# Maxima of a narrow cross attention in four row groups, in the banks of its scores

## What was changed

TensorE's eight maxima matmuls use row groups of 32 rows and write the four banks of `scores`; VectorE takes all eight maxima in one instruction. The maxima of a visit are written when its exponentials are done, and the next visit's scores wait until VectorE has read them. The order inside a visit changes on TensorE (projections, maxima, then the pooling of the same visit instead of the one before) and on VectorE (context split, pooled sums, maxima, shift). Keys, values and shift rows get PSUM banks of their own. ScalarE's order stays. Cut to its core:

```diff
         Q = ps("scores", [P, PAIRS, 2, KD, P])
-        M = ps("maxima", [P, 2, HALF])
-        KV = ps("kv", [P, 2, 2 * P])
+        S = ps("shift_rows", [P, KD, P])
+        K = ps("k", [P, KD, 2 * P])
+        V = ps("v", [P, 2, HD])
...
                 def project_keys(i, c, v, ahead):
...
-                    at_least(pe, v_out, p)
+                    at_least(pe, k_out, p * 2)
...
                 def project_values(i, c, v, ahead):
...
-                    pe.wait_ge(k_out, p * 2 + 2)
+                    at_least(pe, v_out, p)
...
-                def max_part(i, c, v, ahead, half):
+                def maxima(i, c, v, ahead):
...
-                    use_maxima(i, c, v, f"m{half}")
+                    pe.wait_ge(kb_ready, p + 1)
+                    pe.wait_ge(qb_ready, i * 2 + (k + 1))
+                    if c >= 0:
+                        pe.wait_ge(exp_done, tiles_done(i, c, v))
+                    else:
+                        at_least(pe, m_free, p)
                     width = 2 * P if n_tiles(v, ahead) == 2 else LAST_TILE
-                    for j in range(4):
-                        last = nc.tensor.matmul(M[:, j // 2, j % 2 * 2 * P:j % 2 * 2 * P + width],
-                                                qb[:, k % 2, (half * 4 + j) * P:(half * 4 + j + 1) * P],
-                                                kb[:, (v + ahead) % VISITS, half, 0:width], start=True, stop=True)
+                    for ch in range(KD):
+                        for r in range(PAIRS):
+                            rows, pair_at = slice(r * 32, (r + 1) * 32), (ch * PAIRS + r) * P
+                            last = nc.tensor.matmul(Q[:, r, ch, :, :].rearrange("p c n -> p (c n)")[:, 0:width],
+                                                    qb[rows, k % 2, pair_at:pair_at + P],
+                                                    kb[rows, (v + ahead) % VISITS, ch, 0:width], start=True, stop=True)
                     last.then_inc(m_full, 1)
 
                 def scores(i, c, v):
...
-                    if c or v:
+                    if exists(c, v, 7):
+                        pe.wait_ge(m_free, visit(i, c, v, 8))
+                    else:
                         pe.wait_ge(exp_done, tiles_done(i, c, v, 1))
...
                 def body(i, c, v):
                     if c >= 0:
                         scores(i, c, v)
-                        if c or v:
-                            pool_values(i, c, v, 1)
+                    project_values(i, c, v, 9)
+                    project_keys(i, c, v, 10)
+                    maxima(i, c, v, 8)
+                    if c >= 0:
+                        pool_values(i, c, v, 0)
                     if v == 6 and -1 <= c < BATCH - 1:
                         shift_rows(i, c, v)
-                    project_values(i, c, v, 9)
-                    max_part(i, c, v, 8, 0)
-                    project_keys(i, c, v, 10)
-                    max_part(i, c, v, 8, 1)
...
                 # VectorE
-                def max_part(i, c, v, ahead, half):
+                def max_part(i, c, v, ahead):
...
-                    nc.vector.tensor_reduce(mx[:, half * 4:half * 4 + 4, (v + ahead) % VISITS],
-                                            M[:, :, :].rearrange("p x (y n) -> p (x y) n", y=2)[:, :, 0:width],
+                    nc.vector.tensor_reduce(mx[:, :, (v + ahead) % VISITS].rearrange("p (c r) -> p r c", r=PAIRS),
+                                            Q[:, :, :, :, :].rearrange("p r o c n -> p r o (c n)")[:, :, :, 0:width],
                                             AX.X, ALU.max).then_inc(m_free, 1)
...
                 def body(i, c, v):
+                    split_context(i, c, v, 11)
                     if v == 0 and c >= 1:
                         take_pooled(i, c - 1)
-                    if v == 6 and -1 <= c < BATCH - 1:
-                        shift_out(i, c, v)
-                    max_part(i, c, v, 8, 0)
-                    split_context(i, c, v, 11)
-                    max_part(i, c, v, 8, 1)
+                    max_part(i, c, v, 8)
                     if v == 5 and -1 <= c < BATCH - 1:
                         max_all(i, c, v)
+                    if v == 6 and -1 <= c < BATCH - 1:
+                        shift_out(i, c)
```

More of the change, by code:

```diff
@@ L863, in _ @@
                 invert_sums(LAST, 1)
[L866 to L874, removed]
 def narrow_cross_attention_blocks(nc, m, d, t):
@@ L935, in narrow_cross_attention_blocks @@
         m_full, m_free = sem("m_full"), sem("m_free")
+        s_full, s_free = sem("s_full"), sem("s_free")
         max_ready, sh_ready = sem("max_ready"), sem("sh_ready")
@@ L982, in at_least @@
                 eng.wait_ge(s, n)
[L984 to L992, removed]
         with engines_block(nc, m) as block:
@@ L1050, in _ @@
                 pe.wait_ge(set_up, 4)
-                def use_maxima(i, *key):
-                    at_least(pe, m_free, uses(i, *key))
                 def project_keys(i, c, v, ahead):
@@ L1064, in project_keys @@
                         cols = slice(ch * P, (ch + 1) * P)
-                        out = KV[:, ch, 0:o * P].rearrange("p (o n) -> p o n", o=o)
+                        out = K[:, ch, 0:o * P].rearrange("p (o n) -> p o n", o=o)
                         for x, (a, y) in enumerate(((wH[:, 0, cols], cH), (wL[:, 0, cols], cH), (wH[:, 0, cols], cL),
@@ L1080, in project_values @@
                                                     (cHL, wH[:, 1, cols]), (cHL, wL[:, 1, cols]))):
-                            last = nc.tensor.matmul(KV[:, o, :], a[:, o, :], y, start=(x == 0), stop=(x == 4))
+                            last = nc.tensor.matmul(V[:, o, :], a[:, o, :], y, start=(x == 0), stop=(x == 4))
                     last.then_inc(v_projected, 1)
-                def max_part(i, c, v, ahead, half):
+                def maxima(i, c, v, ahead):
                     if not exists(c, v, ahead):
@@ L1088, in max_part @@
                     p, k = visit(i, c, v, ahead), (c * VISITS + v + ahead) // VISITS
-                    if half == 0:
-                        pe.wait_ge(kb_ready, p + 1)
-                        pe.wait_ge(qb_ready, i * 2 + (k + 1))
-                    use_maxima(i, c, v, f"m{half}")
-                    width = 2 * P if n_tiles(v, ahead) == 2 else LAST_TILE
-                    for j in range(4):
-                        last = nc.tensor.matmul(M[:, j // 2, j % 2 * 2 * P:j % 2 * 2 * P + width],
-                                                qb[:, k % 2, (half * 4 + j) * P:(half * 4 + j + 1) * P],
-                                                kb[:, (v + ahead) % VISITS, half, 0:width], start=True, stop=True)
+                    pe.wait_ge(kb_ready, p + 1)
[4 more added lines that the diff above has]
+                        at_least(pe, m_free, p)
+                    width = 2 * P if n_tiles(v, ahead) == 2 else LAST_TILE
+                    for ch in range(KD):
[4 more added lines that the diff above has]
+                                                    kb[rows, (v + ahead) % VISITS, ch, 0:width], start=True, stop=True)
                     last.then_inc(m_full, 1)
@@ L1146, in shift_rows @@
                     pe.wait_ge(max_ready, i * 2 + (c + 2))
-                    use_maxima(i, c, v, "shift")
+                    at_least(pe, s_free, i * 2 + (c + 1))
                     for ch in range(KD):
                         for r in range(PAIRS):
-                            last = nc.tensor.matmul(M[r * 32:(r + 1) * 32, 0, ch * P:(ch + 1) * P], nm[:, ch * PAIRS + r, :],
+                            last = nc.tensor.matmul(S[r * 32:(r + 1) * 32, ch, :], nm[:, ch * PAIRS + r, :],
                                                     m.ident[:, :], start=True, stop=True)
-                    last.then_inc(m_full, 1)
+                    last.then_inc(s_full, 1)
                 project_keys(0, -2, 5, 9)
@@ L1158, in body @@
                         scores(i, c, v)
-                        if c or v:
-                            pool_values(i, c, v, 1)
+                    project_values(i, c, v, 9)
[3 more added lines that the diff above has]
+                        pool_values(i, c, v, 0)
                     if v == 6 and -1 <= c < BATCH - 1:
                         shift_rows(i, c, v)
-                    project_values(i, c, v, 9)
-                    max_part(i, c, v, 8, 0)
-                    project_keys(i, c, v, 10)
-                    max_part(i, c, v, 8, 1)
                 each_visit(pe, body)
-                pool_values(0, BATCH, 0, 1)
             @block.scalar
@@ L1191, in keys_out @@
                     for ch in range(KD):
-                        nc.scalar.activation(kf[:, s, ch, 0:n], KV[:, ch, 0:n], ACT.Identity,
+                        nc.scalar.activation(kf[:, s, ch, 0:n], K[:, ch, 0:n], ACT.Identity,
                                              bias=biases[:, 0, ch:ch + 1]).then_inc(k_out, 1)
@@ L1201, in values_out @@
```

(19 more changed lines are left out.)

## The computation

```python
def _L3_xattn_ref(x, context, w_q, b_q, w_k, b_k, w_v, b_v, w_o, b_o):
    ...
    q = x @ w_q + b_q
    k = context @ w_k + b_k
    v = context @ w_v + b_v
    q = q.reshape(B, Lq, N_HEADS, HEAD)
    k = k.reshape(B, -1, N_HEADS, HEAD)
    v = v.reshape(B, -1, N_HEADS, HEAD)
    scale = 1.0 / np.sqrt(HEAD).astype(np.float32)
    scores = jnp.einsum('bqhd,bkhd->bhqk', q, k) * scale
    weights = jax.nn.softmax(scores, axis=-1)
    out = jnp.einsum('bhqk,bkhd->bqhd', weights, v).reshape(B, Lq, D)
    return out @ w_o + b_o
...
x = x + _L2_xattn_ref(_layernorm(x, axis=-1), ctx_768, ...)
x = x + _L3_xattn_ref(_layernorm(x, axis=-1), ctx_768, ...)
```

## The kernel as it stood

| | |
|---|---|
| time, median of 3 (lowest to highest) | 6056.78 us (6052.53 to 6067.14) |
| profiled execution's own time | 6063.47 us, span 6061.8 us |
| busy in the span: PE, DVE, ACT | 85%, 55%, 41% |
| PE busy from 4600 to 4900 us, in the second block | 275.93 of 300 us, clock 0.98 |
| maximum over 128x1024 elements, and over 128x260 | 1.23 us, 0.43 us |
| scores of two tiles from 3403.24 us, at full clock | 2.0 us to the next matmul |
| scores of two tiles from 3421.24 us, just behind 2.96 us without a TensorE instruction | 3.6 us to the next matmul |

### Profiler output for the unedited kernel

The page is one execution under the profiler, slowest core; times in us unless marked ns, Lnnn a source line. Parts: engine busy times, 40 slices in busy tenths (PEclk is TensorE's granted clock), DMA queues, the critical chain, the costliest instruction groups (busy, mean ns, idle before and its releaser), DMA issues. The chain is left out here.

```text
span 6061.8 us, 130783 instructions
## 1 busy us (share of the span) xinstructions
PE 5137.5 (85%) x50736; PEld 4092.1 (68%) x50736; DVE 3331.0 (55%) x5892; ACT 2513.3 (41%) x4608; POOL 1086.7 (18%) x709
## 2 busy tenths in 40 slices
PE   7999999999644799998789999977898999807999
PEld 4767777776422677776467887856687878706888
DVE  4777777776456444443344444435644444395666
ACT  3545554554212344443335555533355555403333
POOL 2343333333323000000200000012100000002222
PEclk9999999999866899999889999988899999958999
DMA  1111111111000000000011111100111111001111
GB/s 61 42 42 40 42 42 40 41 44 34 11 13 15 35 19 24 25 25 23 18 38 33 34 33 31 35 10 27 44 34 32 33 32 33 15 2 35 47 47 46
DMA packets 116691, 193.45 MB, mean 32 GB/s; under 512 B 13586, under 2 KB 95129, under 8 KB 113178
## 3 DMA queue, kind: packets, MB, share of 16 engines
q1 hardware_dynamic: 112442, 176.22, 9.7%
q0 software_dynamic: 3808, 10.45, 1.0%
HBM read 196.04 MB, written 1.05 MB: 33 GB/s over the span
## 5 line engine op out<-in xcount | busy, mean ns | idle before, releaser
L1247 DVE TENSOR_REDUCE b_max_parts<-b_maxima 128x4 f32<-128x1024 f32 (+1 forms) x448 | 498.2, 1112 | 748.3 <-PE b_maxima L1095 743.6
L540 POOL TENSOR_TENSOR b_e_sum<-b_e_sum,b_e 128x1024 f32<-128x1024 f32 (+1 forms) x176 | 422.3, 2400 | 762.7 <-ACT b_e L742 762.7
L1216 ACT ACTIVATE b_e<-b_scores 128x1024 f32<-128x1024 f32 (+1 forms) x416 | 404.8, 1021 | 322.0 <-PE b_scores L1116 322.0
L841 DVE TENSOR_TENSOR b_eL<-b_e,b_eH 128x1024 fp32r<-128x1024 f32 (+1 forms) x208 | 465.7, 2239 | 124.1 <-ACT b_eH L745 123.1
L742 ACT ACTIVATE b_e<-b_pair 128x1024 f32<-128x1024 f32 (+1 forms) x208 | 213.1, 1025 | 451.0 <-PE b_pair L605 451.0
L1112 PE MATMUL b_scores<-b_q_of_pair,b_keys 32*128 32x128 f32 x6656 | 366.9, 289 | 38.6 <-issue 35.1
L605 PE MATMUL b_pair<-b_qH,b_kHX 128*128 128x512 f32 (+1 forms) x832 | 351.3, 422 | 19.8 <-issue 15.7
L794 DVE TENSOR_REDUCE b_max_parts<-b_pair 128x1 f32<-128x1024 f32 (+1 forms) x256 | 252.3, 988 | 188.0 <-PE b_pair L579 188.0
L1116 PE MATMUL b_scores<-b_shift,b_ones_mat 32*128 32x128 f32 x6656 | 344.8, 277 | 0.0
L1136 PE MATMUL b_acc<-b_e,b_values 128*32 128x128 f32 x6656 | 341.5, 278 | 0.0
L1068 PE MATMUL b_kv<-b_cX,b_w_hi 128*128 128x256 f32 (+1 forms) x896 | 261.7, 303 | 88.8 <-ACT b_values L1202 66.7
(11 more groups left out here) (473 smaller groups left out, 14104.8 us busy)
## 6 DMA issues: line engine op xcount, KB each, us to landing
b_raw<-in_ctx_tiles_dram SPq DMA_DIRECT2D x192, 256.0 KB, 2.8
b_raw<-in_ctx_tiles_dram SPq DMA_DIRECT2D x208, 224.0 KB, 2.5
b_w<-in_l_experts_dram SPq DMA_DIRECT2D x64, 384.0 KB, 3.0
b_ctx_tok<-in_ctok_dram SPq DMA_DIRECT2D x17, 1254.5 KB, 5.4
b_ctx_bf<-in_ctxT_dram POOLq DMA_DIRECT2D x17, 400.2 KB, 4.8
b_w<-in_i_experts_dram SPq DMA_DIRECT2D x17, 384.0 KB, 3.0
b_raw<-in_ctx_tiles_dram SPq DMA_DIRECT2D x32, 128.0 KB, 2.7
b_ctx_bf<-in_ctxT_dram POOLq DMA_DIRECT2D x17, 200.1 KB, 5.5
```

The source lines that it names most:

```text
L540: nc.gpsimd.tensor_tensor(es[0:KT[n], u, :], es[0:KT[n], u, :], e[0:KT[n], s, :], ALU.add).then_inc(es_added, 1)
L841: nc.vector.tensor_tensor(eL[r, s, :], e[r, s, :], eH[r, s, :].bitcast(F32), ALU.subtract).then_inc(eL_ready, 1)
L1216: nc.scalar.activation(e[0:n, s, o, :].rearrange("p (c r n) -> p r c n", c=KD, r=PAIRS), Q[0:n, :, o, :, :], ACT.Exp).then_inc(exp_done, 1)
L1247: nc.vector.tensor_reduce(mx[:, half * 4:half * 4 + 4, (v + ahead) % VISITS], M[:, :, :].rearrange("p x (y n) -> p (x y) n", y=2)[:, :, 0: ...
```

## Expected

A ring of waits through the scores' banks, not TensorE, sets the pace. Per block 14 batches times 6.6 us, plus 4 and 11, less 11, about 90; 180 for both, giving 6,230 us, 8 in 10 between 6,150 and 6,320.

## On the chip

The edit cost 3.9% of the run time.

| | before | after |
|---|---|---|
| time, median (lowest to highest) | 6058.44 us (6052.53 to 6067.14) | 6298.2 us (6290.91 to 6308.84) |
| ratio, 95% interval | | 1.039 [1.0377, 1.0404] |
| span of the profiled execution | 6061.8 us | 6307.2 us |
| first to last exponential, layer 2 | 855.9 us | 989.5 us |
| first to last exponential, layer 3 | 865.6 us | 1004.1 us |

The change makes the kernel 240 us slower. All of it lies in the two narrow cross attentions: they became 133.6 and 138.5 us longer from first to last exponential, and their lead-ins (the work before the first exponential) gave back 16.8 and about 10.6 us (the first exponentials come that much earlier, measured from the start in the first block and from the last exponential of the first block in the second). These add up to the 245 us between the two spans.

What follows compares the result with a forecast made beforehand.

Steps and rivals of the forecast that it cites:

- The ring's length: Middle visit of either narrow cross attention: waits from scores through ScalarE and VectorE back to scores take 8.4 us, against 7.85 before.
- The saving on TensorE: Maxima matmuls in a visit: two rounds of four at once instead of two times four, about 0.65 us less TensorE work.
- the end of the waits between keys and values: TensorE in a visit: the two keys/values waits of about 0.35 to 0.7 us go.
- The first visit of a batch: First of a batch's seven visits: the pooled sums' 3.54 us stand in the ring as well, making 11.95 us.
- The lowered clock: Scores after a batch's first visit: five idle microseconds of TensorE bring its clock down, 1.8 us more.
- the third visit, with its half-size split: Third visit of a batch, one of four half-size visits: put at 7.9 us.
- A batch without a loop turn: Seven visits, 54.3 us before: 59.1 us from the visits, plus 1.8 us of lowered clock, so 6.6 us more.
- The last batch of a block: End of each narrow cross attention: 11 us more, since pooling no longer overlaps the exponentials.
- The gain at the loop's five turns in a block: Loop turns in each block: 11 us less, since the turn's pause now falls partly into a wait.
- The other side: Case for a faster kernel: cast and split run ahead, 7.1 us a visit, about 5,990 us; chance of faster 0.06.
- another sum from the same 7.1 us: Forecast for the changed kernel with VectorE's maximum before its split: batch about 50 us, kernel about 5,905 us (5,870 to 5,960).

## Afterwards

### Why the prediction was right, and where its sum fell short

The main cause of the slowdown is a ring through the shared banks. The changed kernel puts the maxima into the scores' PSUM banks, so the next scores wait for VectorE's maximum; VectorE first does the context split, which waits for ScalarE's cast, which stands behind the exponentials of the same visit, which wait for the scores. With VectorE's order alone changed, maximum before split, the banks still shared and all else of the change in place, the kernel took 5984.97 us: 313 us less than the changed kernel's 6298.2, and 1.3% less than before the change.

**The ring's length: right.** The prediction added it up to 8.4 us for a middle visit against 7.85 before. At full clock a visit took 8.42 us, and its terms came out as expected within about 0.1 us: scores to first exponential 2.22 us, from there to the values copy 1.82 (the two exponentials take 1.94, and the copy starts just before they end), values copy and cast to the split 1.14, the split 0.89, the maximum 2.29, and 0.06 to the next scores. The saving on TensorE came too (eight maxima matmuls in 0.33 us, where each of the two halves of four had taken 0.54 or more), and so did the end of the waits between keys and values (21.4 us over 600 before, none after), but TensorE no longer set the pace, and 89.5 us of waiting for the maximum stand in that stretch instead. By the Trainium skill, TensorEngine Tiling (Array Packing), section PSUM Bottleneck, the reading of PSUM may become the bottleneck after tiling has made TensorE four times as fast. The trace agrees only in part: reading the maxima takes 2.29 us of the ring's 8.42, but two reads of 1.22 us took as long before the change, and what cost the time is what stands ahead of the read in VectorE's order.

**The first visit of a batch: right.** The prediction put the pooled sums, 3.54 us, into the ring after the split: 11.95 us. The trace has 13.46 us from scores to scores, and 1.5 of them are the lowered clock of the next paragraph. Moving the sums alone ahead of the split brought the visit to 9.52 us and gave back about 128 us (6175.01 us).

**The lowered clock: it came, but more often than counted.** The prediction had one stretch of slow scores in a batch, 1.8 us (the two rows it goes by, 3.6 and 2.0 us, make 1.6). The trace of the changed kernel has the following: scores of two middle visits, then of a first, a second and a fourth visit (the columns are window, length, busy time of each engine, then the clock as PEclk, the DMA share and GB/s):

```profile
3457.10:3459.10 2.00, 2.00 (x65) 1.88 (x65) 0.00 (x0) 0.00 (x0) 0.00 (x0) 1.00 0.03 8
3465.50:3467.50 2.00, 1.99 (x64) 1.88 (x64) 0.00 (x0) 0.00 (x0) 0.00 (x0) 1.00 0.03 7
3506.60:3510.20 3.60, 3.55 (x64) 3.40 (x64) 0.00 (x0) 0.00 (x0) 0.00 (x0) 0.53 0.02 5
3520.10:3523.50 3.40, 3.39 (x64) 3.19 (x64) 0.00 (x0) 0.00 (x0) 0.00 (x0) 0.56 0.00 0
3539.40:3541.40 2.00, 2.00 (x65) 1.88 (x65) 0.00 (x0) 0.00 (x0) 0.00 (x0) 1.00 0.04 13
```

The waits ahead of the last three:

```profile
3506.65 0.67 PE L1096 MATMUL b_scores<-b_q_of_pair,b_keys 32*128 32x128 f32 x8 [1.87 <-DVEq L1244]
...
3520.11 0.50 PE L1096 MATMUL b_scores<-b_q_of_pair,b_keys 32*128 32x128 f32 x8 [2.79 <-DVE b_max_parts L1231]
...
3539.39 0.50 PE L1096 MATMUL b_scores<-b_q_of_pair,b_keys 32*128 32x128 f32 x8 [2.68 <-DVE b_max_parts L1231]
```

The same 64 matmuls take 2.0 us at 2.4 GHz and 3.4 to 3.6 where the clock is at 1.2 GHz most of the time. TensorE had just waited 1.87 us for the shift in the first visit, and 1.95 us for the accumulator and 2.79 us for the maximum ahead of the second's. So the batch shown lost about 1.5 and 1.3 us, not 1.8 once; in the batch before it, behind a turn of the loop, the fourth visit lost 0.8 us behind a wait of 2.67 us. The length of the wait alone does not tell when this happens: behind 2.68 us, in the last rows here, and behind 2.87 us, at 3457.09 us, the clock stayed at 1.00.

**Missed: GpSimd in the ring.** The prediction gave the third visit, with its half-size split, 7.9 us. It takes 9.55 from scores to scores, since VectorE's subtraction of half size takes 1.97 to 1.99 us there instead of 0.29, next to GpSimd's masked queries of 2.38 us. Both start on events just behind the exponentials; before the change VectorE's split came later. With GpSimd held back until the split was done, the visit took 7.85 us and the kernel 6238.68, about 69 us less. The time of a step that the prediction took from the kernel before thus did not hold once another engine ran beside it.

**The batch and the total.** A batch without a loop turn was predicted at 60.9 us (54.3 and 6.6) and measured at 63.3 (3502.98 to 3566.26 us, same instruction of VectorE); the 2.4 us are GpSimd's 1.6 and about 1 us of clock. Over 14 batches and two blocks that is 67 us. The last batch of a block, where pooling no longer overlaps the next scores and exponentials, was put at 11 us more and measured at 14.7: most visits take 6.01 us against 4.12, and two a block take 1.6 us longer still, the pooling in them at a clock of 0.53 to 0.54 in the first block. The gain at the loop's five turns in a block was smaller than the 11 us taken off: in the first block a turn cost 3.1 us instead of 4.7, which makes 8. The terms of the sum add up to 96 us a block, which it rounded to 90. Not in the sum were the lead-ins, which became 27 us shorter in both blocks together. So 180 us were predicted and 240 measured: the term too small is the batch, 6.6 us where 9.0 were measured. That the total still fell into the range, near its upper end of 6,320, is in part luck: without the shorter lead-ins, which nobody had foreseen, it would have been about 6,325.

**The other side** was that cast and split run ahead of the ring. They cannot in the program order of the changed kernel; where VectorE's order lets the maximum go first, a visit takes 7.36 us and the kernel 5984.97, near the 7.1 us and 5,990 us named for that case. The closeness of the total says little: another sum from the same 7.1 us came to 5,905.

### What to carry to other kernels

When two users of a buffer are made to take turns, write down the whole ring from the first use to the next, through every engine's program order, and not only the instructions that touch the buffer: here about 1.1 us of the 8.42 in a middle visit (7.36 with the read first), and 3.5 us more in the first visit of a batch, stood in it only because VectorE did unrelated work before the read that frees the banks. Put the read that frees a shared buffer first in its engine's order, and work with slack behind it. A visit that has moved off TensorE's pace also moves when the other engines run, so look at who runs next to whom.

### What the runs showed of the hardware

- A VectorE subtraction with two SBUF inputs and 128 elements per partition took 1.99 us beside a GpSimd multiplication that had started 0.55 us before it, and ended 0.16 us after it; the same operation without it took 0.29 us. A VectorE maximum that reads only PSUM kept its 2.29 us beside the same GpSimd operation. This agrees with the Trainium skill, SBUF — State Buffer, section Who interferes with whom: a VectorE instruction with two SBUF inputs and a GpSimd instruction that reads SBUF share a read interface, and the order of issue decides which of them waits, while a VectorE instruction with at most one SBUF input, outside its two-port modes, does not contend. That the reads and not the writes are what collides is not shown by a run here.
- TensorE's granted clock fell in the work behind some waits and not behind others of about the same length. In the changed kernel 64 matmuls took 3.6 us at 0.53 behind a wait of 1.87 us and 3.4 us at 0.56 behind 2.79, but 2.0 us at 1.00 behind 1.55, 2.68 and 2.87. With the pooled sums moved, 64 matmuls behind a wait of 2.68 us took 3.30 us at 0.58. What decides between the two was not tried.
- At the turn of the hardware loop TensorE stood still for 2.92 to 3.42 us before the change. In the first of the two blocks it was 3.68 to 4.42 us in the changed kernel and 4.25 to 4.43 in the one with the maximum first, and in the second block 3.20 to 3.92 and 2.99 to 3.37. Why the same turn costs different times was not tried; over all ten turns the changed kernel stood still about 7 us longer.
